# Seven half-block products instead of eight in the rails projection of a graph and FFN kernel

**Profiler page.** The page is one execution under the profiler, slowest core; times in us unless marked ns, Lnnn a source line. Parts: engine busy times, 40 slices in busy tenths (PEclk is TensorE's granted clock), DMA queues, the critical chain, the costliest instruction groups (busy, mean ns, idle before and its releaser), DMA issues. The chain is left out here.

```text
span 2937.1 us, 35177 instructions
## 1 busy us (share of the span) xinstructions
PE 2798.4 (95%) x13070; PEld 1848.2 (63%) x13070; DVE 1596.8 (54%) x2547; ACT 810.5 (28%) x947; POOL 106.9 (4%) x108
## 2 busy tenths in 40 slices
PE   8999299889999999999999999999999899989998
PEld 5555178656666666666666666666666566666676
DVE  6766868765555555555555555555556743222111
ACT  3111276432322322222222223222222221011111
POOL 0000000000000000000000000000000000000121
PEclk9999699889999999999999999999999999999999
DMA  4201300111111111111111111111111001113896
GB/s 149 58 27 34 77 1 1 69 64 44 39 65 35 41 63 35 41 63 35 54 51 37 67 35 41 63 35 41 63 35 64 11 3 21 39 64 118 303 339 202
DMA packets 107969, 192.69 MB, mean 66 GB/s; under 512 B 24395, under 2 KB 71629, under 8 KB 107899
## 3 DMA queue, kind: packets, MB, share of 16 engines
q1 hardware_dynamic: 101462, 176.39, 18.4%
q0 software_dynamic: 4896, 10.25, 1.4%
q10 hardware_dynamic: 1540, 5.12, 0.4%
HBM read 157.47 MB, written 27.40 MB: 63 GB/s over the span
## 5 line engine op out<-in xcount | busy, mean ns | idle before, releaser
L1128 PE MATMUL rails_ps_acc<-rails_w_hi,rails_hid_hi 128*125 128x512 f16 x2560 | 971.1, 379 | 3.0 <-DVE rails_hid_lo L992 3.0
L1128 PE MATMUL rails_ps_acc<-rails_w_lo,rails_hid_hi 128*125 128x512 f16 x2560 | 970.9, 379 | 0.0
L1128 PE MATMUL rails_ps_acc<-rails_w_hi,rails_hid_lo 128*125 128x512 f16 x2560 | 970.8, 379 | 0.0
L1078 DVE SCALAR_TENSOR_TENSOR keep_X<-rails_ps_acc,rails_out_scale,keep_X 125x512 f32<-125x512 f32 x640 | 478.5, 749 | 689.7 <-PE rails_ps_acc L1128 689.7
L901 ACT ACTIVATE rails_act_f<-rails_ps_h,keep_scale_gelu 128x1000 f32<-128x1000 f32 x160 | 175.2, 1095 | 1191.8 <-PE rails_ps_h L1114 1191.8
L1128 PEld LDWEIGHTS rails_ps_acc<-rails_w_hi,rails_hid_lo 128*125 128x125 f16 x2560 | 349.7, 137 | 203.4 <-issue 0.6
L1128 PEld LDWEIGHTS rails_ps_acc<-rails_w_hi,rails_hid_hi 128*125 128x125 f16 x2560 | 349.7, 137 | 195.5 <-issue 3.9
L1128 PEld LDWEIGHTS rails_ps_acc<-rails_w_lo,rails_hid_hi 128*125 128x125 f16 x2560 | 349.7, 137 | 190.8 <-issue 0.4
L992 DVE SCALAR_TENSOR_TENSOR rails_hid_lo<-rails_act_f,keep_scale_hidden,rails_hid_hi 128x1000 f16<-128x1000 f32 x160 | 200.6, 1253 | 49.8 <-ACT rails_hid_hi L909 49.8
L909 ACT ACTIVATE rails_hid_hi<-rails_act_f,keep_scale_hidden 128x1000 f16<-128x1000 f32 x160 | 180.5, 1128 | 31.1 <-ACT rails_act_f L901 29.7
L755 PE MATMUL att_ps_o<-att_zh,counts_room 125*125 125x257 f32 x800 | 175.7, 383 | 6.2 <-DVE counts_room L664 6.2
(11 more groups left out here) (285 smaller groups left out, 2425.3 us busy)
## 6 DMA issues: line engine op xcount, KB each, us to landing
carried_w_land<-cproj SPq DMA_DIRECT2D x32, 2048.0 KB
ffn_w<-W SPq DMA_DIRECT2D x51, 1024.0 KB, 12.4
rails_xs<-rails_xt_hi SPq DMA_DIRECT2D x64, 78.1 KB, 2.1
rails_xs<-rails_xt_lo SPq DMA_DIRECT2D x64, 78.1 KB, 2.1
keep_X<-x SPq DMA_DIRECT2D x10, 448.0 KB
z_d<-open_z SPq DMA_DIRECT2D x10, 448.0 KB
att_zh<-z_d SPq DMA_DIRECT2D x4, 1120.0 KB
xn_d<-ffn_xn SPq DMA_DIRECT2D x10, 448.0 KB
```

Of the source, the lines that this page charges most:

```text
L1078: nc.vector.scalar_tensor_tensor(to, ps_acc[0:P, j, :], out_scale[b][0:P, 0:1], to, ALU.mult, ALU.add).then_inc(acc_used, 1)
L1128: mm = nc.tensor.matmul(ps_acc[0:P, j, :], hid[k2][l][:, k, (j // 2) * P:(j // 2 + 1) * P], w[b][r][:, k, cols], start=(k == 0 and n == 0) ...
```

**Starting point.**

- median of 3 runs: 2937.23 us (2936.04 to 2938.47)
- profiled execution: 2938.83 us, its span 2937.1 us
- mean granted TensorE clock: 0.975
- busy: TensorE matmul, VectorE, ScalarE, GpSimd: 2798.4 us (95%), 1596.8 (54%), 810.5 (28%), 106.9 (4%)
- projection matmuls L1128: 3 x 2560 of 512 columns
- VectorE and ScalarE between 1000 and 2000 us of the span: 560.10 us, 284.00 us busy

**Task.**

```python
x = x + gnn0(layernorm(x), W, a_l, a_r, src, dst)             # attention over 20000 edges
# second layer, "rails": 64 rails of 16 columns, 4 heads, 64 hidden values a rail and head
xr = layernorm(x).reshape(t, 64, 16)
y  = einsum('tri,hrij->thrj', xr, rail_maker)
z  = einsum('thrj,hrkj->thrk', y, rail_up_proj)
h  = gelu(z.reshape(t, 16384))
x  = x + h @ w_cproj.T                                        # 1250 x 16384 by 16384 x 1024
x = x + gnn1(layernorm(x), W, b)
x = x + experts(layernorm(x), ...)
```

**Patch.** Two pairs and all nodes are now one unit. Its gelu values form 2 x 2 blocks (pair by half of the nodes, a11 to a22) and its weights 2 x 2 blocks (pair by half of the output columns, b11 to b22), and the 2 x 2 block product is taken with seven block products instead of eight. The left factors are a11, a11-a21, a21+a22, a22+a21-a11, a22, a12-(a22+a21-a11) and a12, summed in float32 on VectorE; the right ones b11, b22-b12, b12-b11, b22-b12+b11, b21-(b22-b12+b11), b22 and b21, summed on GpSimd. Three of the products go to accumulators of their own in SBUF (`acc`), the others to quarters of X, over all 16 units; what these share is added at the end of the stage, mostly on GpSimd, and X's upper right quarter has the lower right one taken from it at the start. A product has 5 tiles by 12 matmuls of 512 columns into 5 banks; hidden values use the other 3. The scales come from bounds, sums of absolute values on ScalarE, in place of peaks on VectorE. The transposed input no longer stays in SBUF: it is stored to DRAM and loaded again by pairs. Rounding, low parts and takes are done in larger pieces (1000 and 1500, 2048, and 1024 or 512 elements).

```diff
--- before.py
+++ after.py
-HID_UP = 7
+HID_UP = 5
...
+    SOURCE_A = ("a11", "a11", "a21", "a11", "a22", "a11", "a12")
+    SOURCE_W = ("b11", "b22", "b12", "b11", "b11", "b22", "b21")
+    SCALE = (0, 1, 1, 1, 2, 1, 2)
+    BLOCK = {"a11": (0, 0), "a12": (1, 0), "a21": (0, 1), "a22": (1, 1)}
+    AT = {"b11": (0, 0), "b12": (0, 1), "b21": (1, 0), "b22": (1, 1)}
+    HIDDEN = {1: "a12", 4: "a21", 5: "a11", 6: "a22"}
+    PARTS = ((0, 0, 2), (2, 4, 5), (0, 2, 4))
+    TOP = {"b12": 0, "b11": 1, "b22": 2, "b21": 3}
...
+        raw = {n: c.sb(f"raw_{n}", [128, HEADS, WN], F32) for n in BLOCK}
+        hid = [{n: c.sb(f"hid_{n}{k}", [128, HEADS, WN], F16) for n in ("hi", "lo")} for k in range(2)]
+        acc = c.sb("acc", [128, 3, HALF_T, BANK], F32)
+        acc1, acc6, acc7 = [acc[0:P, k] for k in range(3)]
...
+        def goal(q, a, b):
+
+            half, cols = ((None, None), (None, None), (1, 1), (None, None), (1, 0), (0, 1), (0, 0))[q]
+            if half is None:
+                return (acc1, acc7, None, acc6)[q][:, a:b, :]
+            return X[:, half * HALF_T + a:half * HALF_T + b, cols * BANK:(cols + 1) * BANK]
...
+                def x_store(t):
+                    sp.wait_ge(xt_hi_set, t + 1)
+                    sp.dma_start(xt_d[0, :, t], stage[t % STAGES]["hi"].rearrange("p o f -> p (o f)")).then_inc(stored[t % STAGES], 16)
+                    sp.wait_ge(xt_lo_set, t + 1)
+                    sp.dma_start(xt_d[1, :, t], stage[t % STAGES]["lo"].rearrange("p o f -> p (o f)")).then_inc(stored[t % STAGES], 16)
...
+                def x_load(b, octet, quarter):
                     for q in range(4):
-                        part = "lo" if q % 2 else "hi"
-                        sp.dma_start(xs[b][32 * q:32 * q + 32, :], xt[part][rows, octet, :]).then_inc(xs_in[b], 16)
-
...
+                        sp.dma_start(xs[b][32 * q:32 * q + 32, :].rearrange("p (t f) -> p t f", t=TILES),
+                                     xt_d[q % 2, quarter * 32:quarter * 32 + 32, :, octet * P:(octet + 1) * P]).then_inc(xs_in[b], 16)
...
+                for t in range(TILES):
+                    x_store(t)
                 sp.dma_start(row[:], bias.partition_broadcast(128)).then_inc(row_in, 16)
...
+                for k in range(STAGES):
+                    sp.wait_ge(stored[k], 32 * TILES // STAGES)
+                x_load(0, 0, 0)
+                x_load(1, 0, 1)
...
-                    nc.gpsimd.partition_all_reduce(w_top[:, 0:K4], w_max[:], 128, bass.bass_isa.ReduceOp.max).then_inc(top_set, 1)
...
+                def t3(u):
+                    pool.wait_ge(w_in["b12"], 16 * u + 16)
+                    pool.wait_ge(w_in["b22"], 32 * u + 16)
+                    pool.wait_ge(summed, 4 * u + 3)
+                    nc.gpsimd.tensor_tensor(b_of["b22"], b_of["b22"], b_of["b12"], ALU.subtract).then_inc(t_set, 1)
+
+                def t1(u):
+                    pool.wait_ge(t_set, 4 * u + 1)
+                    nc.gpsimd.tensor_tensor(b_of["b12"], b_of["b12"], b_of["b11"], ALU.subtract).then_inc(t_set, 1)
+
+                def t2(u):
+                    pool.wait_ge(w_lo_set, 7 * u + 1)
+                    pool.wait_ge(t_set, 4 * u + 2)
+                    nc.gpsimd.tensor_tensor(b_of["b11"], b_of["b22"], b_of["b11"], ALU.add).then_inc(t_set, 1)
+
+                def t4(u):
+                    pool.wait_ge(w_in["b21"], 16 * u + 16)
+                    pool.wait_ge(w_lo_set, 7 * u + 4)
+                    nc.gpsimd.tensor_tensor(b_of["b11"], b_of["b21"], b_of["b11"], ALU.subtract).then_inc(t_set, 1)
...
+                def body(u, b, left):
+                    t1(u)
+                    spread_top("b21", u)
+                    t2(u)
+                    t4(u)
                     if left >= 1:
-                        spread_max(s + 1)
-
-                over_pairs(pool, body)
+                        for name in ("b12", "b11", "b22"):
+                            spread_top(name, u + 1)
+                        t3(u + 1)
...
+                last = 21 * (UNITS - 1) + 3
+                pool.wait_ge(acc_used, last + 3)
+                nc.gpsimd.tensor_tensor(acc6, acc6, acc1, ALU.add).then_inc(pool_added, 1)
+                nc.gpsimd.tensor_tensor(quarter_of(0, 0), quarter_of(0, 0), acc1, ALU.add).then_inc(pool_added, 1)
+                pool.wait_ge(acc_used, last + 9)
+                nc.gpsimd.tensor_tensor(quarter_of(0, 1), quarter_of(0, 1), quarter_of(1, 1), ALU.add).then_inc(pool_added, 1)
+                pool.wait_ge(acc_used, last + 12)
+                pool.wait_ge(pool_added, 3)
+                nc.gpsimd.tensor_tensor(quarter_of(0, 1), quarter_of(0, 1), acc6, ALU.add).then_inc(pool_added, 1)
+                pool.wait_ge(late_added, 1)
+                nc.gpsimd.tensor_tensor(quarter_of(1, 1), quarter_of(1, 1), acc7, ALU.add).then_inc(pool_added, 1)
+                pool.wait_ge(acc_used, last + 15)
+                nc.gpsimd.tensor_tensor(quarter_of(1, 0), quarter_of(1, 0), acc7, ALU.add).then_inc(pool_added, 1)
...
+                    nc.scalar.activation(junk, b_of[name], ACT.Abs, accum_out=sums[:, k:k + 1]).then_inc(summed, 1)
...
+                def a_hi(u, q, b, piece):
+                    n = 7 * u + q
+                    if q in (0, 4, 6):
+                        act.wait_ge(gelu_set[SOURCE_A[q]], 3 * u + (3 if piece else 1))
+                    else:
+                        act.wait_ge(s_set, 4 * u + (q if q < 4 else 4))
+                    act.wait_ge(acc_sum, 5 * n + (5 if piece else 2))
                     act.sem_inc(act_tick, 1)
-                    nc.scalar.activation(hid[k]["hi"][:], act_f[k][:], ACT.Copy,
-                                         scale=scales["hidden"][:, 0:1]).then_inc(hid_hi_set, 1)
+                    nc.scalar.activation(hid[(q + b) % 2]["hi"][:, :, PIECES[piece]], raw[SOURCE_A[q]][:, :, PIECES[piece]], ACT.Copy,
+                                         scale=scales["hidden"][:, 0:1]).then_inc(a_hi_set, 1)
...
+                def w_hi(u, q, b):
+                    n = 7 * u + q
+                    if q in (0, 6):
+                        act.wait_ge(w_in[SOURCE_W[q]], 16 * u + 16)
+                    elif q == 5:
+                        act.wait_ge(w_in["b22"], 32 * u + 32)
+                    else:
+                        act.wait_ge(t_set, 4 * u + q)
+                    act.wait_ge(scale_set, 3 * u + SCALE[q] + 1)
+                    act.wait_ge(acc_sum, 5 * n + 5)
+                    act.sem_inc(act_tick, 1)
+                    k = SCALE[q]
+                    nc.scalar.activation(w[(q + b) % 2]["hi"], b_of[SOURCE_W[q]], ACT.Copy,
+                                         scale=w_scale[:, k:k + 1].bitcast(F32)).then_inc(w_hi_set, 1)
...
-                    nc.vector.tensor_reduce(w_max[:, k:k + 1], w_land[b][:, k, :], AX.X, ALU.max,
-                                            apply_absolute_value=True).then_inc(max_set, 1)
...
+                def a_lo(u, q, b, piece):
+                    n = 7 * u + q
+                    dve.wait_ge(a_hi_set, 2 * n + piece + 1)
+                    part = hid[(q + b) % 2]
+                    nc.vector.scalar_tensor_tensor(part["lo"][:, :, PIECES[piece]], raw[SOURCE_A[q]][:, :, PIECES[piece]],
+                                                   scales["hidden"][:, 0:1], part["hi"][:, :, PIECES[piece]],
+                                                   ALU.mult, ALU.subtract).then_inc(a_lo_set, 1)
+
+                def w_lo(u, q, b):
+                    n, k = 7 * u + q, SCALE[q]
+                    dve.wait_ge(w_hi_set, n + 1)
+                    part = w[(q + b) % 2]
+                    nc.vector.scalar_tensor_tensor(part["lo"], b_of[SOURCE_W[q]], w_scale[:, k:k + 1].bitcast(F32), part["hi"],
+                                                   ALU.mult, ALU.subtract).then_inc(w_lo_set, 1)
+
+                def s3(u):
+                    dve.wait_ge(gelu_set["a21"], 3 * u + 3)
+                    dve.wait_ge(a_lo_set, 14 * u + 4)
+                    nc.vector.tensor_tensor(raw["a11"][:], raw["a11"][:], raw["a21"][:], ALU.subtract).then_inc(s_set, 1)
+
+                def s1(u):
+                    dve.wait_ge(gelu_set["a22"], 3 * u + 3)
+                    dve.wait_ge(s_set, 4 * u + 1)
+                    nc.vector.tensor_tensor(raw["a21"][:], raw["a21"][:], raw["a22"][:], ALU.add).then_inc(s_set, 1)
+
+                def s2(u):
+                    dve.wait_ge(a_lo_set, 14 * u + 6)
+                    nc.vector.tensor_tensor(raw["a11"][:], raw["a22"][:], raw["a11"][:], ALU.subtract).then_inc(s_set, 1)
+
+                def s4(u):
+                    dve.wait_ge(gelu_set["a12"], 3 * u + 3)
+                    dve.wait_ge(a_lo_set, 14 * u + 10)
+                    nc.vector.tensor_tensor(raw["a11"][:], raw["a12"][:], raw["a11"][:], ALU.subtract).then_inc(s_set, 1)
+
+                def take(u, q, a, b):
+                    n, k = 7 * u + q, SCALE[q]
```

(231 more changed lines are left out.)

310 lines of the change are left out of this document (174 added, 136 removed).

**Predicted.** The prediction took TensorE to bound the rails stage: 2937 - 207 (removed matmuls) + 15 (waits) + 18 (start) + 13 (end) = 2776 us, range 2745 to 2835.

**Effect.** Faster: a run takes 4.4% less time than it did.

| | before | after |
|---|---|---|
| median | 2936.81 us (2936.04 to 2938.47) | 2808.09 us (2806.42 to 2809.25) |
| span of the profiled execution | 2937.1 us | 2804.7 us |

Ratio 0.9561, 95% interval 0.9544 to 0.9577: 4.4% faster. It lies in the stated range; the predicted 2776 us was 32 us too low.

What follows compares the result with a forecast made beforehand.

Steps and rivals of the forecast that it cites:

- The main cause: Rails stage: TensorE's projection matmuls go from 7680 to 6720, removing 960 x 0.216 = 207 us from the path.
- larger pieces on VectorE: Rival set up for the experiments: the gain comes from larger pieces, not fewer matmuls; no chance given.
- VectorE fits: Rails stage, per pair of input blocks: VectorE needs about 74 us, TensorE 95, so VectorE keeps up.
- The small waits in every unit: Rails stage: TensorE waits where VectorE and GpSimd contend or handovers slip, about 1 us per pair, 15 in all.
- The step that failed: End of the stage: statistics (20 at 0.65 us) and eight low parts of the next weights (8 x 1.28), +13 us.
- VectorE's own extra work in the unit: Rival set up for the experiments: VectorE's own added work causes the last unit's waits; no chance given.
- The start: Start of the stage: turned input stored and reloaded, three ScalarE weight sums, first product rounded in large pieces, +18 us.
- The way to slower: Rails stage: GpSimd's sums hold VectorE, products take 15.5 us rather than 13.5, near 2980 us; slower given 0.04.

**Why the prediction was right, and where it fell short.**

**The main cause.** The rails stage is bound by TensorE's matmuls of 512 columns, 0.216 us apart, and 960 of 7680 are gone: 207 us by the arithmetic of the prediction, and the kernel went from 2936.8 to 2808.1 us. With the matmuls of one of a unit's seven products issued twice (7680 again) and nothing else changed, the changed kernel went from 2808.1 to 3001.6 us. So they are worth 193 us there, as a product twice as long hides some 10 us of waits, and the rest of the change costs 63 us net against the kernel before. TensorE's busy time fell from 2798.4 to 2605.1 us. That larger pieces on VectorE gave the gain is refuted: with 7680 matmuls the new form is slower than the old one.

**VectorE fits.** The prediction put VectorE at 74 us of work per unit (two pairs of rails, seven block products) against 95 for TensorE. A unit came out at 96.5 us (999.76 to 1096.25, the starts of its first sum in two units), against 107.9 for ten old steps, with VectorE busy for 80 of 96 us, the time in which GpSimd held it included. Its pieces cost what the estimates said: 1.26 + 1.78 us for a low part, 2.34 for weights, 2.75 for a sum, 1.27 for a take of two banks.

**The small waits in every unit** were put at 15 us, with contention of GpSimd named as their source. They were 18 us outside of the last unit (3 in the kernel before), and with the weight sums on GpSimd cut to 8 columns those between 715 and 2055 us fell from 16.8 to 1.9 us and the kernel took 2782.5 us. GpSimd's sum of 2048 elements takes 4.49 us where nothing holds it, within the 2.6 to 5.2 that were estimated. GPSIMD Engine Reference of the Trainium skill, section 3.1, has 4497 ns for a `tensor_tensor` add of 2048 float32 elements on GpSimd, and the trace agrees.

**The step that failed: the last unit.** The sum had +13 us for the end of the stage, for statistics and the low parts of the next weights, and nothing for the six sums of 2560 elements that GpSimd does in the last of the 16 units. The end by itself came close (+14.8 us from the last projection matmul to the next layer's first), in part by luck: the terms named for it, 20 x 0.65 and 8 x 1.28 us, make 23.2 and not 13, and the prediction does not say what it took off. But during the six sums VectorE's low parts came late (13.63 us for 3), TensorE waited 19.2 us, and at a granted clock of 0.88 the matmuls between lost some 8 us more. With those sums cut to 8 columns the kernel took 2778.2 us, 30 less, and the clock at the end of the stage was 1.00. That is nearly the whole miss of 32 us. VectorE's own extra work in the unit was not the cause: with all of it in place and only GpSimd's sums cut, TensorE waited for none of it; and done by VectorE, with 17 us more for it to do, the same sums gave 2793.8 us, 14 less than on GpSimd, though 13.3 us of waits in that unit were left.

**The start** was put at +18 and was +12.8 us: the reload of the turned input costs 9.7 us of waiting against 6.3, and gelus that TensorE waits for 7.5. The three weight sums on ScalarE (1.9 us each) fitted in gaps while it rounded the turned input.

**The way to slower** that was named, GpSimd holding VectorE so long that every product takes 15.5 us, has its mechanism right and its size wrong (112 products of 2 us more are also 224 us, near 3000 and not 2980). In the units ahead of the last, VectorE was held for 2.4 to 4.3 us at a time (read in the unit from 1000 us), and TensorE waited about 1 us a unit; that the rest ended within the slack of two part buffers and five banks is an inference. In the last unit GpSimd had four sums directly behind one another (2104 to 2130 us), then two (2137 to 2151) and one, and there its sums became what TensorE waited for.

SBUF — State Buffer of the Trainium skill, section "Who interferes with whom", says that a VectorE instruction with two SBUF inputs contends with a GpSimd instruction that reads SBUF, that the ports they share are an exclusive lock, and that the order of issue decides which of them waits. The trace agrees, with VectorE's first sum of a unit and the two GpSimd sums around it: 7.08 us = 4.3 of wait + 2.75 of work, and 6.93 = 2.5 + 4.5 on the other side.

**What to carry to other kernels.**

Where matmuls fill a stage, count those that an algebraic change removes and multiply by the distance of their starts, then look at each end of the stage separately: the shared parts of such a scheme, all put off to one last unit, cost as much as the small waits of all the other units (19 us against 18), and the clock on top. Work on GpSimd that reads SBUF is not free beside a busy VectorE, since it stops each instruction there with two sources in SBUF until it ends, even one of a single column. The six end sums were better on VectorE itself (2.8 us each against 6.5 to 8.2, and 14 us for the kernel). Whether the weight sums would be too was not tried. Sums left on GpSimd belong, by these rows, where VectorE takes results out of PSUM or reduces; no run moved them there.

**What the hardware showed that was not expected.**

- The hold is all or nothing, by instruction: a VectorE instruction of one column with its sources in SBUF took 3.30 us in place of 0.21 behind a GpSimd sum, while a take from PSUM ran at its usual 1.27 us beside the same sum.
- Waits of 4 to 10 us in an otherwise full stage went along with a fall of the mean granted clock from 1.00 to 0.88 over 86 us, some 8 us on top of the waits; without the waits the clock stayed at 1.00, and waits of at most 1.3 us in the units between left it there.
